# Scaled and split output weights kept in DRAM and loaded as two parts

### What is the reference?

```python
yg = y * jax.nn.silu(gate)
yg_g = yg.reshape(Bsz, S, NG, GROUP)
rstd = jax.lax.rsqrt(jnp.mean(jnp.square(yg_g), axis=-1, keepdims=True) + EPS)
out = (yg_g * rstd).reshape(Bsz, S, INTER) * norm_w
return out @ out_proj_w.T
```

### Which lines change?

In the first batch row (u below 8) each step scales and splits two tiles of the next unit's output weights (for u = 7, those of group 0): loads a tile, ScalarE writes the rounded part and then the scaled tile in place, GpSimd subtracts, and both parts are stored to a DRAM tensor. From the second unit on, the weights are loaded from there as two parts, 4 MB a unit in place of 2 MB. The first unit splits its weights in step 1 as before. The output projection takes its three passes in another order, the pass with the weights' rest last. The squares are written to the PSUM tile `pB` without the stride, and the sum over them goes to a small tile. To make room, `csg` takes the space of `bT`, and the chunk decays get a tile of their own; the loads of these and of the channel parameters move to other places in the steps.

```diff
@@ sync engine
-            def load_wo(u):
-                if u:
+            def load_raw_wo():
+                sp.wait_ge(stat_stored, 16)
+                for i in range(4):
+                    sp.dma_start(wo_room[:, 1, 2 * i:2 * i + 2, :], w_out[0, :, 2 * i:2 * i + 2, :]
+                                 ).then_inc(wo_in[i], 16)
+
+            def load_wo(u, v):
+
+                if v == 0:
+                    sp.wait_ge(o_stored, 16 * XT * min(u, G))
+                    sp.wait_ge(hi_read, CPB * u)
+                else:
                     sp.wait_ge(out_mm, CPB * u)
-                else:
-                    sp.wait_ge(stat_stored, 16)
-                for i in range(4):
-                    sp.dma_start(wo_room[:, 1, 2 * i:2 * i + 2, :], w_out[u % G, :, 2 * i:2 * i + 2, :]
-                                 ).then_inc(wo_in[i], 16)
+                for i in range(2):
+                    sp.dma_start(wo[:, v, 4 * i:4 * i + 4, :].bitcast(F32), wo_pieces[u % G, :, v, 4 * i:4 * i + 4, :]
+                                 ).then_inc(wo_in[2 * v + i], 16)
+
+            def load_o(i):
+
+                if i:
+                    sp.wait_ge(o_stored, 16 * i)
+                sp.dma_start(os_room[:, 1, :], w_out[(i // XT + 1) % G, :, i % XT, :]).then_inc(o_in, 16)
+
+            def store_o(i):
+                sp.wait_ge(o_lo, i + 1)
+                sp.dma_start(wo_pieces[(i // XT + 1) % G, :, :, i % XT, :], os[:, :, :].bitcast(F32)).then_inc(o_stored, 16)
...
+                if q == 0 and u + 1 < U:
+                    load_chan(u + 1)
+                if u < G:
+                    load_o(XT * u + 2 * q)
                 for job in j[0]:
                     load_after(job)
...
                 if (n + 1) % CPB and n + 1 < NS:
                     load_ecs(n + 1)
+                if u < G:
+                    store_o(XT * u + 2 * q)
                 for job in j[2]:
                     load_after(job)
-                if q == 1 and u + 1 < U:
-                    load_chan(u + 1)
+                if u < G:
+                    load_o(XT * u + 2 * q + 1)
                 if q == 0 and u:
-                    load_wo(u)
+                    load_wo(u, 0)
+                    load_wo(u, 1)
...
                 for job in j[4]:
                     load_after(job)
+                if u < G:
+                    store_o(XT * u + 2 * q + 1)
@@ GpSimd: called behind the pieces j[1], and at the end of the step
+            def o_rest(i):
+                pool.wait_ge(o_scaled, i + 1)
+                pool.tensor_tensor(os[:, 1, :], os_room[:, 1, :], os[:, 0, :].bitcast(F32), ALU.subtract
+                                   ).then_inc(o_lo, 1)
@@ ScalarE: o_rounded is called behind the pieces j[1] and j[3]
             def y_square(n):
-                if n:
-                    act.wait_ge(ssq_mm, n)
-                act.activation(ysq_lt.rearrange("p l t -> p t l"), y[:, :, :], ACT.Square, scale=GC ** -0.5).then_inc(sq_done, 1)
+                act.activation(tview(pB), y[:, :, :], ACT.Square, scale=GC ** -0.5).then_inc(sq_done, 1)
...
+            def o_rounded(i):
+                u, t = i // XT + 1, i % XT
+                if t == 0:
+                    act.wait_ge(chan_in[u % 2], 16 * (u // 2 + 1))
+                act.wait_ge(o_in, 16 * (i + 1))
+                act.activation(os[:, 0, :], os_room[:, 1, :], ACT.Identity, scale=chp[:, u % 2, 1, t:t + 1]
+                               ).then_inc(o_hi, 1)
+                act.wait_ge(o_hi, i + 1)
+                act.activation(os_room[:, 1, :], os_room[:, 1, :], ACT.Identity, scale=chp[:, u % 2, 1, t:t + 1]
+                               ).then_inc(o_scaled, 1)
...
-                if q == 1:
-                    act.wait_ge(chan_in[u % 2], 16 * (u // 2 + 1))
-                    scale_wo(u, 0, XT // 2)
+                if n == 1:
+                    act.wait_ge(chan_in[0], 16)
+                    scale_wo(0, XT // 2)
@@ VectorE
             def squares(n):
                 dve.wait_ge(sq_done, n + 1)
-                dve.tensor_reduce(ysq[:, 0:P], ysq_lt, AXX, ALU.add
+                if n:
+                    dve.wait_ge(ssq_mm, n)
+                dve.tensor_reduce(red[:, :], tview(pB).rearrange("p t l -> p l t"), AXX, ALU.add
                                   ).then_inc(red_done, 1)
...
-                if q == 1:
-                    scale_wo(u, 0, XT // 2)
+                if n == 1:
+                    scale_wo(0, XT // 2)
@@ TensorE: project_out
-                pe.wait_ge(wo_hi, XT * (u + 1))
+                if u:
+                    pe.wait_ge(wo_in[0], 16 * (u + 1))
+                    pe.wait_ge(wo_in[1], 16 * (u + 1))
+                else:
+                    pe.wait_ge(wo_hi, XT)
                 ring_free(job)
                 for t in range(XT):
                     pe.matmul(bank(job)[:, :], yhl[:, 0, t, :], wo[:, 0, t, :], start=(t == 0), stop=False)
-                pe.wait_ge(wo_lo, XT * (u + 1))
-                for t in range(XT):
-                    pe.matmul(bank(job)[:, :], yhl[:, 0, t, :], wo[:, 1, t, :], start=False, stop=False)
                 pe.wait_ge(y_lo, n + 1)
                 for t in range(XT):
-                    mm = pe.matmul(bank(job)[:, :], yhl[:, 1, t, :], wo[:, 0, t, :], start=False,
+                    mm = pe.matmul(bank(job)[:, :], yhl[:, 1, t, :], wo[:, 0, t, :], start=False, stop=False)
+                mm.then_inc(hi_read, 1)
+                if u:
+                    pe.wait_ge(wo_in[2], 16 * (u + 1))
+                    pe.wait_ge(wo_in[3], 16 * (u + 1))
+                else:
+                    pe.wait_ge(wo_lo, XT)
+                for t in range(XT):
+                    mm = pe.matmul(bank(job)[:, :], yhl[:, 0, t, :], wo[:, 1, t, :], start=False,
                                    stop=(t == XT - 1))
                 mm.then_inc(out_mm, 1)
```

More of the change, by code:

```diff
@@ L46, in build @@
 def build(nc, hid_t, hid_rows, w_pieces, w_dt, conv_wb, chan, dt_bias, w_out, ffn_gate, ffn_up, ffn_down,
-          neg_heads, identity, tri, last_row, out, cs_rows, ecs_rows, stat_rows, sums):
+          neg_heads, identity, tri, last_row, out, cs_rows, ecs_rows, stat_rows, sums, wo_pieces):
     with ExitStack() as ctx:
@@ L69, in build @@
         wo_room, wo = sb_shared(("wo_room", [P, 2, XT, DM], F32), ("wo", [P, 2, XT, DM], F32R))
+        os_room, os = sb_shared(("os_room", [P, 2, DM], F32), ("os", [P, 2, DM], F32R))
         yhl = sb("yhl", [P, 2, XT, P], F32R)
@@ L78, in build @@
         xD = sb("xD", [P, XT, P])
-        ysq = sb("ysq", [P, P * XT])
         y = sb("y", [P, XT, P])
@@ L82, in build @@
         cacc = sb("cacc", [P, 2, S])
-        gst = sb("gst", [P, 2, S_CS, CPB, HG])
-        csg = sb("csg", [P, CPB, HG])
+        gst = sb("gst", [P, 2, S_CD, CPB, HG])
+        cdg = sb("cdg", [P, CPB, HG])
         cpar = sb("cpar", [P, 2, CT, TAPS + 1])
@@ L89, in build @@
         bT = sb("bT", [P, P])
+        red = sb("red", [P, P])
         small = sb("small", [P, 8])
@@ L101, in build @@
         wo_flat = wo_room[:, :, :, :].rearrange("p x k c -> p (x k c)")
+        csg = bT[:, 0:CPB * HG].rearrange("p (c h) -> p c h", c=CPB)
         hid_raw = wo_flat[:, 0:KT * TOK].rearrange("p (k t) -> p k t", k=KT)
@@ L109, in build @@
         z = y[:, :, :].rearrange("p t l -> p (t l)")
-        absz = ysq[:, :]
-        ysq_lt = ysq[:, :].rearrange("p (l t) -> p l t", t=XT)
+        absz = ecsb[:, :, :].rearrange("p t l -> p (t l)")
         csf = xds[:, :, :].rearrange("p h d -> p (h d)")
@@ L141, in build @@
         wo_lo = sem("wo_lo")
+        o_in = sem("o_in")
+        o_hi = sem("o_hi")
+        o_scaled = sem("o_scaled")
+        o_lo = sem("o_lo")
+        o_stored = sem("o_stored")
+        hi_read = sem("hi_read")
         gst_in = [sem("gst_in0"), sem("gst_in1")]
         csg_in = sem("csg_in")
+        cdg_in = sem("cdg_in")
         cpar_in = [sem("cpar_in0"), sem("cpar_in1")]
@@ L345, in load_chan @@
                     sp.wait_ge(xd_done, CPB * (u - 1))
-                    sp.wait_ge(wo_lo, XT * (u - 1))
+                    sp.wait_ge(o_scaled, XT * min(u - 1, G))
+                    sp.wait_ge(wo_lo, XT)
                 sp.dma_start(chp[:, u % 2, :, :], chan[u % G]).then_inc(chan_in[u % 2], 16)
@@ L352, in load_gst, with load_cdg @@
                     sp.wait_ge(xds_done, kS(CPB * (u - 1)))
-                    sp.wait_ge(st_dec, kD(CPB * (u - 1)))
                 b, g = divmod(u, G)
                 src = stat_rows[g].rearrange("p (q c h) -> p q c h", q=NSTAT, c=NCH)
-                sp.dma_start(gst[:, u % 2, :, :, :], src[:, 0:S_CS, b * CPB:(b + 1) * CPB, :]
+                sp.dma_start(gst[:, u % 2, :, :, :], src[:, 0:S_CD, b * CPB:(b + 1) * CPB, :]
                              ).then_inc(gst_in[u % 2], 16)
+            def load_cdg(u):
+                if u:
+                    sp.wait_ge(st_dec, kD(CPB * u))
+                b, g = divmod(u, G)
```

(66 more changed lines are left out.)

### What did one profiled run look like?

The page is one execution under the profiler, slowest core; times in us unless marked ns, Lnnn a source line. Parts: engine busy times, 40 slices in busy tenths (PEclk is TensorE's granted clock), DMA queues, the critical chain, the costliest instruction groups (busy, mean ns, idle before and its releaser), DMA issues.

```text
span 2000.2 us, 25738 instructions
## 1 busy us (share of the span) xinstructions
PE 1809.0 (90%) x9648; PEld 1431.4 (72%) x9648; DVE 1456.8 (73%) x1624; ACT 1189.1 (59%) x1466; POOL 915.5 (46%) x637
## 2 busy tenths in 40 slices
PE   7879898989989898789898998989898989598998
PEld 6668686868768686668687786868686868486584
DVE  4787778877787879687887778787877788744121
ACT  4767566766757575567667575657675667452020
POOL 3345355554535445344545454454453555344050
PEclk9989899999999899899999899989998999799999
DMA  4723334342434243343534342433443343432130
GB/s 150 233 84 121 109 106 145 100 156 92 149 88 164 74 139 118 95 130 118 175 105 142 97 155 79 152 99 104 132 122 108 109 142 101 132 90 79 34 108 21
DMA packets 166524, 232.93 MB, mean 116 GB/s; under 512 B 26272, under 2 KB 98592, under 8 KB 166144
## 3 DMA queue, kind: packets, MB, share of 16 engines
q1 hardware_dynamic: 166400, 231.28, 37.6%
HBM read 224.94 MB, written 6.29 MB: 116 GB/s over the span
## 4 chain that ended last, share of the span: by engine, by line
PE 75%; DVE 19%; issue 3%; ACT 2%; DMA 1%; POOL 0%; SPq 0%; DVEq 0%; POOLq 0%; ACTq 0%
PE ring L1081 39%; DVE wo L906 10%; PE ring L1121 7%; PE ring L1124 6%; PE ring L1127 6%; PE pB L1226 5%; PE ring L1101 4%; DVE cacc L772 3%; PE pA L1193 3%; PE pA L1207 3%; PE pA L1144 2%; DVE pB L823 1%; DVE y L830 1%; DVE ysq L865 1%; DVE pA L871 1%
## 5 line engine op out<-in xcount | busy, mean ns | idle before, releaser
L1081 PE MATMUL ring<-hid,w 128*128 128x512 f32 (+1 forms) x3984 | 961.3, 396 | 21.1 <-DVE hid L977 10.9
L1081 PEld LDWEIGHTS ring<-hid,w 128*128 128x128 f32 (+1 forms) x3984 | 742.4, 189 | 187.6 <-issue 16.8
L499 POOL TENSOR_TENSOR w<-w_room,w 128x512 fp32r<-128x512 f32 (+1 forms) x332 | 438.6, 1328 | 666.0 <-ACT w L604 665.4
L772 DVE SCALAR_TENSOR_TENSOR cacc<-ring,cpar,cacc 128x511 f32<-128x511 f32 (+2 forms) x480 | 358.5, 747 | 192.6 <-ACT cacc L614 177.8
L684 ACT ACTIVATE E<-E 128x1024 f32<-128x1024 f32 x128 | 135.3, 1057 | 183.5 <-DVE E L852 183.5
L614 ACT ACTIVATE cacc<-ring,cpar 128x512 f32<-128x512 f32 x160 | 124.0, 775 | 191.3 <-PE ring L1081 151.1
L1207 PE MATMUL pA<-xds,bT 128*128 128x512 f32 x192 | 118.1, 747 | 112.5 <-DVE xD L874 108.5
L622 ACT ACTIVATE xc<-cacc 128x512 f32<-128x512 f32 x160 | 102.6, 642 | 192.1 <-DVE cacc L772 192.0
L604 ACT ACTIVATE w<-w_room 128x512 fp32r<-128x512 f32 (+1 forms) x332 | 203.9, 620 | 3.7 <-DMA w_room<-w_pieces 3.6
L906 DVE SCALAR_TENSOR_TENSOR wo<-wo_room,chp,wo 128x512 fp32r<-128x512 f32 x128 | 201.2, 1629 | 0.0
L813 DVE TENSOR_TENSOR xdt<-pA,gst 128x1024 f32<-128x1024 f32 x64 | 78.1, 1220 | 116.0 <-PE pB L1226 88.7
(11 more groups left out here) (103 smaller groups left out, 2287.1 us busy)
## 6 DMA issues: line engine op xcount, KB each, us to landing
w_room<-w_pieces SPq DMA_DIRECT2D x288, 256.0 KB, 2.9
E<-cs_rows SPq DMA_DIRECT2D x128, 512.0 KB, 4.8
wo_room<-w_out SPq DMA_DIRECT2D x64, 512.0 KB, 5.6
ecsb<-ecs_rows SPq DMA_DIRECT2D x96, 256.0 KB, 4.3
w_room<-ffn_gate SPq DMA_DIRECT2D x20, 256.0 KB, 3.1
w_room<-ffn_up SPq DMA_DIRECT2D x20, 256.0 KB, 3.2
wo_room<-hid_t SPq DMA_DIRECT2D x2, 1024.0 KB, 6.2
acc<-hid_rows SPq DMA_DIRECT2D x8, 256.0 KB, 3.5
```

Source lines behind the costliest of these rows:

```text
L499: pool.tensor_tensor(w[:, k, 1, :, 0:r], w_room[:, k, 1, :, 0:r], w[:, k, 0, :, 0:r].bitcast(F32), ALU.subtract).then_inc(w_lo, 1)
L772: dve.scalar_tensor_tensor(out=o, in0=bank(job)[:, 0:S - d], scalar=cpar[:, u % 2, t, TAPS - 1 - d:TAPS - d], in1=o, op0=ALU.mult, op1=ALU ...
L1081: mm = pe.matmul(bank(job)[0:r, :], w[:, wslot(job), x, k, 0:r], hid[:, v, k, :], start=(i == 0), stop=(i == len(passes) - 1))
```

### How long did it take before?

| | before |
|---|---|
| time, median of 3 | 2004.69 us (2003.1 to 2005.67) |
| time of the profiled execution | 2002.01 us, span 2000.2 us |
| busy | PE 1809.0 us (90%), DVE 1456.8 (73%), ACT 1189.1 (59%), POOL 915.5 (46%) |
| chain that ended last | PE 75%, DVE 19%, issue 3%, ACT 2%, DMA 1% |
| mean granted clock of TensorE | 0.95 |
| DMA | 232.93 MB, mean 116 GB/s, 37.6% of 16 engines |
| ACT L604, rounding of a 128x512 tile | 620 ns |
| POOL L499, rest of a 128x512 tile | 1328 ns |
| ACT L679, squares, strided write | 2228 ns |

### Did it help?

Change in run time: -5.9%.

The kernel takes 1885.6 us in place of 2005.2 (medians of four runs each): ratio 0.941, 95% interval 0.939 to 0.943. The gain is 120 us, where 147 us were forecast.

A forecast was written before the change was run, and what follows sets the result against it. TensorE was taken to pace the kernel, running dry behind VectorE's weight split; about 150 us saved, less 0 to 3 us a unit for late pieces and mostly hidden store waits, gave 1858 us, range 1828 to 1905.

The forecast's parts named there:

- The first term: Second step of each unit: without VectorE's weight split, 34.2 us falls to 23 or 24, about 150 us in all.
- The step that failed: First batch row: stores and sync-queue waits for them cost under 1 us a step, mostly hidden by five piece buffers.
- The other terms: Doubled weight loads: 0 to 3 us a unit; ScalarE's four 0.6 us activations and GpSimd's two 1.3 us subtractions fit each step.
- The strongest way to the other side: First batch row: store-held sync queue delays piece loads, TensorE loses 5 us in each of 32 steps; 2015 us.

### Why was the prediction right about the way and short of the size?

The time fell from 2005.2 to 1885.6 us because VectorE no longer splits the output weights in units 1 to 15; that alone was worth 173 us. Some 50 us of it were lost again in the first batch row, where ScalarE and GpSimd now split the weights tile by tile and late loads held ScalarE.

**The cause of the gain.** The prediction said that VectorE's part of the weight split, eight tiles of 1.6 us in the second step of each unit, leaves TensorE idle there, and that this step would come down from 34.2 to 23 or 24 us once the split is gone. That is what happened: with the split alone taken out of units 1 to 15 of the kernel before, the time was 1831.6 us in place of 2004.2 us, and the step took 23.4 us; the squares in PSUM alone gave 2004.4 us, nothing. In units 8 to 14 of the changed kernel the step takes 23.4 us too. Of the 81.2 us that those units gained, 59.3 us are idle time of TensorE that went (751.5 - 692.2), and 21.9 us are busy time, 692.2 against 670.3 us for the same matmuls: before, the mean granted clock was 0.81 to 0.90 in these steps, behind the gap, and after it is 1.00.

**The first term mis-sized.** I put the gain at about 10 us a unit, 150 us in all. It is 11.6 us a unit where nothing disturbs it ((751.5 - 670.3) / 7), and 173 us in all by the run with the split alone taken out. I had read one unit, whose second step took 34.2 us; in six of units 1 to 14 it took 36.2 us, with TensorE busy for 27.8 us at a clock of 0.81 in place of 25.6 us at 0.90.

**The step that failed.** The stores, and the sync queue's waits for them, were put at under 1 us a step, mostly hidden by the five buffers for pieces of the input weights. In the first batch row the tile-by-tile split, stores and waits together, cost 46 us in units 1 to 7 alone (729.8 us, against 683.7 us with the traffic but without the engines' work), 1.6 us a step on average: some 22 us in the second steps, 19 us in the fourth, 5 us in the first step of unit 7. And the buffers of the pieces were not where it had to be hidden. ScalarE waited 51 us for tiles of output weights that came late: one buffer goes through load, two activations, a subtraction and a store, and the next load is issued only when the store has landed. ScalarE takes a tile just ahead of the first tap of a convolution piece, in its program's order, so a wait of 2 to 3 us there delays VectorE, then the scaled inputs, then TensorE. The traffic alone cost next to nothing (1835.6 us for the whole kernel, against 1831.6 us with the split left out), and so did the engines' work alone (1836.5 us). With both, and ScalarE's wait for the tile's landing cut, it was 1859.7 us; with ScalarE's tiles moved behind the convolution pieces 1848.4 us. So the wait ahead of the tap is shown for 24 to 28 of the 46 us. The rest is read from the traces and not shown by a change: in the first of these two runs ScalarE waited for the norm weights, 2.5 us in each of six units, whose load is issued behind a held store as well; in the second it waited for pieces of the input weights, 67.1 us in all, the longest time for pieces issued right behind the 4 MB of output weights. How the remainder divides among the loads that a held store delays stays open.

The Trainium skill says in "DMA: Bandwidth & Descriptors", section "Anatomy of one DMA — SWDGE (gpsimd) path", that any semaphore wait of a DMA happens on the issuing sequencer, before dispatch. The trace agrees, here for transfers that the sync engine issues: its waits for GpSimd ahead of the stores sum to 291.1 us in units 1 to 7, and the loads of decays, norm weights and tiles that stand behind a store were issued only after its wait had ended.

**The other terms.** The doubled weights, 4 MB a unit, were to cost 0 to 3 us a unit through late pieces. By themselves they cost nothing: 670.3 us in units 8 to 14 with 4 MB and with 2 MB. That ScalarE's and GpSimd's new work fits into the steps was right, but narrowly: with the work alone the last convolution tap of the step came 1.7 us before its end, and VectorE's scaled inputs were ready 0.6 us before TensorE asked for them. The four activations in each step took 0.72 us each, not 0.6. The square went from 2.2 to 1.0 us as expected, off the path. The strongest way to the other side that I named, that the sync queue held by each store's landing delays the weight pieces, had the right queue and the wrong path: the loss was 1.6 us a step, not 5, and in the changed kernel ScalarE's waits for the pieces were 10.0 us, against 51.2 us for the tiles. The queue was held for 291.1 us by waits for GpSimd and for 105.3 us by landings in units 1 to 7. The two errors had opposite signs, and it is luck that the forecast came within 28 us: 23 us more gain than I had, and some 50 us lost again in the first batch row. With the first alone corrected the forecast would have been 1835 us; the time is 1885.6 us.

### What carries over to other kernels?

When work moves from a full engine to engines with time to spare, what counts is not only whether it fits their busy time, but what stands behind it in each engine's program order: put an operation that waits for a load behind the ones that feed the critical engine. A store that waits for compute delays every load behind it in the same issuing queue, so look for the small loads there (parameters, the next tile) and not only the large ones. To tell work from traffic, run each without the other: if neither costs anything alone, the price is in the link between them.

### What was not expected of the hardware?

The burst of the 4 MB weight load moved more in a window of 4 us than the 2 MB burst of before, which had 374 GB/s. Two windows of after, at the turn to the second step of unit 10 (us, busy time of PE, PEld, DVE, ACT, POOL, granted clock, DMA share, GB/s):

```profile
1136.00:1140.00 4.00, 4.00 (x19) 3.26 (x18) 0.00 (x0) 3.45 (x5) 0.44 (x1) 1.00 1.01 426
1140.00:1144.00 4.00, 4.00 (x46) 3.46 (x45) 3.03 (x4) 1.93 (x3) 2.10 (x2) 1.00 1.01 428
```

The weights now come in 1 MB loads, in place of 512 KB, with runs of 8 KB in each partition; the 426 GB/s hold for 8 us with all DMA engines busy, and TensorE has no gap in it. The size of the loads is not shown to be the reason: with the split taken out and 2 MB a unit in 512 KB loads, a window of 4 us (594.2 to 598.2) had 409 GB/s. The Trainium skill, in "Perfetto Trace Analysis", section "Roofline", says that a single active core can pull more than its share of 358 GB/s and is bounded by its 16 DMA engines at about 435 GB/s; the two windows agree.
